# Holding the first stores back until the last weights are in, and moving pieces of statistics, in an eight-core layer kernel

## The chip, the cores and the metric

The kernel runs on the 8 cores of one Trainium2 chip. Every core works on its own 2,048 tokens and never talks to another core. The metric is the device time of the slowest core, in microseconds (us).

## The reference, cut to what matters

```python
x = u                                               # 2 x 8192 tokens, 4096 wide
x = x + s4(layernorm(x))                            # a causal convolution along the 4096 channels
xn = layernorm(x); xf = xn.reshape(-1, 4096)
scores = xf @ Wr.T                                  # 64 experts
gates = softmax(top_k(scores, 16))                  # the other 48 gates are zero
h = einsum('nd,krd->nkr', xf, A)                    # 64 experts x rank 16 = 1024 columns
out = einsum('nkr,kdr->nd', h * G[:, :, None], B)
x = x + out * 2.0
```

## The kernel before, in words

A core's tokens are eight groups (`NG`) of 256, and each group is 16 chunks (`NC`) of 256 channels, so a core has 128 chunks. A chunk is a tile of 128 partitions by 512 numbers (two halves of 128 channels, 256 tokens each) in `ring`, a ring of 21 slots (`R`). `At_sb` and `Bt_sb` hold the two weights A and B in bf16 for the whole run. B arrives during group 0 in eight DMAs `Bt_sb<-bt_in` that GpSimd issues, each with its own semaphore `btd[0]` to `btd[7]`; they read f32 and write bf16.

**What a group g goes through.** The layer norm before the convolution needs mean and variance of every token over all 4096 channels. They come from a second copy of the input with tokens on the partitions: 16 pieces `tokst<-u_tok` for each group, each a DMA and one `bn_stats` on VectorE (`vector_stat`, line 320). The pieces of groups 3 to 7 go through three buffers, those of group 2 through five (three in `tokst`, one each in `hs` and `hp`). A piece can be fetched when the statistic that used its buffer before is done, and SyncE issues these DMAs in one order with everything else that it issues. After the 16th piece `vector_ln1` and `vector_diag` make the scale, TensorE spreads it over the partitions (`tensor_bcast`, L609) and ScalarE copies it to `MbRb`. Then GpSimd normalises chunk by chunk, in two passes over it (`gpsimd_xn`, L1054 and L1056), TensorE convolves the chunk (`tensor_conv`, L760 to L774, with `state` carried from chunk to chunk), VectorE adds the result to the ring slot (`vector_x1`, L483) and ScalarE makes a bf16 copy (L918).

When all 16 chunks are there, TensorE does the scores (`tensor_scores`, L801) and the product with A in four parts (`tensor_h`, L789, banks 4 to 7). VectorE builds the gates (`vector_gate`) and then makes the four gated parts (`vector_hp(g, k)`, L551 and L557). TensorE transposes each part (`tensor_tr`, L813), ScalarE copies it to `HT` (`scalar_ht`, L943), and the **output pass** begins: for each of 16 output chunks 16 matmuls against B (`tensor_out`, L830), an addition on VectorE (`vector_y`, L487), and a store that ScalarE issues (`scalar_store`, L924). In group 0 the output chunks 2q and 2q+1 wait for `btd[q]`.

**How the groups overlap.** The output pass of group g is interleaved with the convolutions of group g+1: after output chunk i comes the convolution of chunk i-2 (i-9 in group 0, the list `LAG`). The first four convolutions (`FILL`) stand between the four transposes. What is left after the output pass (two chunks; nine, numbers 7 to 15, in group 1) is done in `conv_left`, interleaved with the product with A.

**Ring and stores.** A slot is loaded again when the store of its chunk has landed: `sync_refill(n)` on SyncE waits for the store of chunk n and then issues the load of chunk n+21. Chunks 16 to 20 are loaded ahead; the loads of chunks 21 to 31, still of group 1, wait for the stores of chunks 0 to 10 of group 0. Behind refill 10 SyncE has the five first pieces of group 2, then refills 11 to 15, then the other pieces of group 2.

**Where the statistics stand.** For each group g the pieces of group g+2 are spread over VectorE's order: `NPA[g]` ahead of the gates, `NPB[g]` inside the gated parts, in front of `vector_hp(g, 3)`, `NP2[g]` in the output pass, one with each of its last chunks, and the rest behind the last `vector_x1` of the next group. VectorE takes its instructions in order, so a piece that has not landed holds up all that is behind it:

```python
for k in range(4):
    vector_hp(v, g, k)
    if k == 2 and g + 2 < NG:
        for q in range(NPA[g], NPE[g]):
            vector_stat(v, 16 * (g + 2) + q)
```

Of the kernel before, what the change touches and what calls it, by code (L numbers as in the profile page):

```python
# [14 lines left out]
NG = 8  # L15
GT = 256
NC = 16
NCK = NG * NC
NDB = 32
XW = 322  # L20
R = 21
# [4 lines left out]


NPA = [0, 0] + [4] * (NG - 2)
NPB = [0] + [4] * (NG - 1)
NP2 = [0, 7] + [3] * (NG - 2)  # L30
NPE = [a + b for a, b in zip(NPA, NPB)]
FILL = 4
LAG = [9] + [2] * (NG - 1)
# [5 lines left out]
def build_nc():  # L39
# [115 lines left out]
    t_h, t_sc, gv, ga = sem("t_h"), sem("t_sc"), sem("gate_v"), sem("gate_a")  # L155
    v_hs, v_hp, t_tr, s_ht = sem("v_hs"), sem("v_hp"), sem("t_tr"), sem("s_ht")
    t_o, v_y = sem("t_o"), sem("v_y")
    s_wr, t_a1, v_a1 = sem("s_wr"), sem("t_a1"), sem("v_a1")

    IDF = identf.ap()  # L160
# [36 lines left out]
    def slot(n):  # L197
        return ring.ap()[:, (n % R) * 512:(n % R + 1) * 512]
# [71 lines left out]
        return 2 + n % NC if n >= NC and n % NC in (2, 3) else n % 2  # L270

    def out_bank(n):
        return 4 + (n + 2) % 4


    def conv_after(g, i):
# [202 lines left out]
    def vector_x1(v, n):  # L479
# [2 lines left out]
            wait_x(v, n)  # L482
        v.tensor_tensor(slot(n), slot(n), bank(cv_bank(n)), ALU.add).then_inc(v_x1, 1)  # L483

    def vector_y(v, n):
        v.wait_ge(t_o, n + 1)
        v.scalar_tensor_tensor(slot(n), bank(out_bank(n)), 2.0, slot(n), ALU.mult, ALU.add).then_inc(v_y, 1)  # L487
# [72 lines left out]
    def prog_vector(v):  # L560
# [10 lines left out]
        for g in range(NG):  # L571
            if g:
                for c in conv_left(g):
                    vector_x1(v, NC * g + c)

                    if g == 1 and c >= 9:
                        vector_stat(v, 32 + c - 9)
            if g + 1 < NG:
                for q in range(7 if g == 1 else NPE[g - 1] + NP2[g - 1] if g else 8, 16):
                    vector_stat(v, 16 * (g + 1) + q)  # L580
                vector_ln1(v, g + 1)
                vector_diag(v, g + 1)
# [11 lines left out]
            if g + 1 < NG:  # L594
                for c in range(FILL):
                    vector_x1(v, NC * (g + 1) + c)
            for i in range(NC):
                vector_y(v, NC * g + i)
                if g + 1 < NG:
                    for c in conv_after(g, i):  # L600
                        vector_x1(v, NC * (g + 1) + c)
                if g + 2 < NG and i >= NC - NP2[g]:
                    vector_stat(v, 16 * (g + 2) + NPE[g] + i - (NC - NP2[g]))

# [212 lines left out]
    def tensor_out(t, n):  # L817
# [14 lines left out]
                             skip_group_check=True)  # L832
        m.then_inc(t_o, 1)

    def prog_tensor(t):
        tensor_setup(t)
        for c in range(NC):
# [8 lines left out]
        for g in range(NG):  # L846
# [36 lines left out]
            if more:  # L883
                tensor_conv(t, NC * (g + 1) + 1)
                tensor_conv(t, NC * (g + 1) + 2)
            tensor_tr(t, g, 3)
            if more:
                tensor_conv(t, NC * (g + 1) + 3)
            for i in range(NC):
                tensor_out(t, NC * g + i)  # L890
                if more:
                    for c in conv_after(g, i):
                        tensor_conv(t, NC * (g + 1) + c)


    def scalar_ln1(a, g):
# [19 lines left out]
    def scalar_x1b(a, n):  # L916
        a.wait_ge(v_x1, n + 1)
        a.copy(x1b_chunk(n % NC), slot(n).rearrange("p (b t j) -> p b t j", b=2, t=2)).then_inc(s_x1, 1)  # L918

    def scalar_store(a, n):  # L920
        a.wait_ge(v_y, n + 1)
        if n >= NSTO:
            a.wait_ge(sty[n % NSTO], 16 * (n // NSTO))
        a.dma_start(out=y_out.ap()[n], in_=slot(n)).then_inc(sty[n % NSTO], 16)  # L924
# [78 lines left out]
    def prog_scalar(a):  # L1003
# [6 lines left out]
        for g in range(NG):  # L1010
# [23 lines left out]
            for i in range(NC):  # L1034
                cs = conv_after(g, i) if more else []
                for c in cs:
                    scalar_state(a, n1 + c)
                scalar_store(a, NC * g + i)
                for c in cs:
                    scalar_x1b(a, n1 + c)  # L1040

# [99 lines left out]
        y.dma_start(out=slot(n), in_=u_in.ap()[n]).then_inc(ldx[n % NLD], 16)  # L1141

    def sync_refill(y, n):
        y.wait_ge(sty[n % NSTO], 16 * (n // NSTO + 1))
        if n + R < NCK:
            sync_load(y, n + R)

# [125 lines left out]
```

## Time and profile before

| what | value |
|---|---|
| median of the runs | 710.96 us |
| the profiled execution's own time | 710.09 us |
| its span on the slowest core (core 0) | 708.5 us |
| spans of the eight cores | 701.4 to 708.5 us |
| TensorE busy (matmul) on core 0 | 671.6 us, 95% |
| VectorE, ScalarE, GpSimd busy | 53%, 25%, 45% |
| DMA moved, mean | 115.64 MB, 163 GB/s |

The span runs from a core's first instruction to its last; the profiled execution's own time is 1.6 us more than the longest span. Matmuls are pipelined and their ends are modelled, so the busy share of TensorE is not the share of its peak. The granted clock says how much of TensorE's full clock of 2.4 GHz the chip gave: 1.00 is that, 0.50 is 1.2 GHz.

### The profile page before, as it was taken

What the parts mean: (1) busy time and instruction counts of PE and PEld (TensorE: products, weight loads), DVE (VectorE), ACT (ScalarE), POOL (GpSimd) and SP (SyncE); (2) the same over time, 40 slices, a digit from 0 to 9 for tenths busy, and PEclk for the clock granted to TensorE, in tenths of its full rate; (3) what the DMA queues carried; (4) which work ended last, traced back from release to release, by engine and by line L of the source; (5) the groups of instructions that cost most, each with busy time, mean ns of one, the idle gap of its engine ahead of it and who ended that gap; (6) DMA issues with size and microseconds to landing.
All of it is one profiled execution on the core that took longest, in us unless ns stands there. A gap on an engine that the chain in (4) does not pass through costs nothing.

```text
span 708.5 us, 15269 instructions; the slowest of 8 cores (701.4 to 708.5 us)
## 1 busy us (share of the span) xinstructions
PE 671.6 (95%) x5045; PEld 486.1 (69%) x5084; DVE 374.6 (53%) x788; ACT 175.6 (25%) x399; POOL 319.2 (45%) x267
## 2 busy tenths in 40 slices
PE   7889899978989999899999999999999999999988
PEld 3766566854548855687668865786678765885577
DVE  4753575324674657455574646555664536451433
ACT  3623313013132311223131312232132313131100
POOL 0470144058175816186166806493348607581000
PEclk9999999989999999999999999999999999999999
DMA  7999999998416872476517661576238610650024
GB/s 216 218 169 169 312 181 166 205 285 273 149 61 202 235 217 61 133 219 203 162 60 247 189 206 48 157 228 207 91 111 242 198 63 1 210 178 16 1 90 149
DMA packets 54764, 115.64 MB, mean 163 GB/s; under 512 B 6112, under 2 KB 6432, under 8 KB 53536
## 3 DMA queue, kind: packets, MB, share of 16 engines
q1 hardware_dynamic: 31904, 64.33, 31.1%
q0 software_dynamic: 4352, 16.78, 14.7%
q10 hardware_dynamic: 18432, 33.56, 13.2%
q8 instruction: 43, 0.70, 0.4%
q14 instruction: 33, 0.27, 0.1%
HBM read 97.87 MB, written 33.55 MB: 185 GB/s over the span
## 4 chain that ended last, share of the span: by engine, by line
PE 70%; DMA 11%; DVE 10%; issue 5%; POOL 3%; ACT 1%; DVEq 1%; SPq 0%; POOLq 0%; ACTq 0%
PE B L830 28%; PE B L789 19%; PE B L801 5%; DMA tokst<-u_tok 4%; DMA y_out<-ring 4%; PE B L640 2%; DVE bns L320 2%; PE B L732 2%; DVE hs L551 2%; DVE hp L557 2%; PE B L762 2%; DMA ring<-u_in 2%; PE B L764 1%; PE B L763 1%; PE B L774 1%
## 5 line engine op out<-in xcount | busy, mean ns | idle before, releaser
L1054 POOL TENSOR_TENSOR xm<-ring,MbRb 128x512 f32<-128x512 f32 x112 | 145.7, 1301 | 234.1 <-ACT MbRb L906 120.5
L830 PE MATMUL B<-HT,Bt_sb 128*128 128x256 bf16 x2048 | 239.2, 276 | 6.7 <-DMA Bt_sb<-bt_in 5.7
L789 PE MATMUL B<-At_sb,X1B 128*128 128x512 bf16 x990 | 228.2, 380 | 4.2 <-ACT X1B L918 2.5
L830 PEld LDWEIGHTS B<-HT,Bt_sb 128*128 128x128 bf16 x2048 | 202.2, 99 | 34.5 <-issue 9.0
L789 PEld LDWEIGHTS B<-At_sb,X1B 128*128 128x128 bf16 x1024 | 99.1, 98 | 113.3 <-issue 8.4
L487 DVE SCALAR_TENSOR_TENSOR ring<-B,ring 128x512 f32<-128x512 f32 x128 | 88.4, 691 | 139.6 <-PE B L830 139.6
L1056 POOL TENSOR_TENSOR xnr<-xm,MbRb 128x512 bf16<-128x512 f32 x112 | 146.1, 1305 | 16.1
L483 DVE TENSOR_TENSOR ring<-ring,B 128x512 f32<-128x512 f32 x128 | 85.9, 684 | 58.1 <-PE B L774 57.3
L914 ACT CAST state<-B 128x256 bf16<-128x256 f32 x120 | 44.6, 372 | 205.4 <-PE B L771 101.2
L918 ACT CAST X1B<-ring 128x512 bf16<-128x512 f32 x128 | 77.1, 619 | 62.1 <-DVE ring L483 62.1
L320 DVE BATCH_NORM_STATS2 bns<-tokst 128x6 f32<-128x512 f32 x90 | 59.7, 687 | 46.0 <-DMA tokst<-u_tok 45.8
L801 PE MATMUL B<-X1B 128*128 128x194 bf16 x512 | 44.0, 246 | 0.0
L801 PEld LDWEIGHTS B<-X1B 128*128 128x128 bf16 x512 | 42.8, 97 | 1.7
L943 ACT COPY HT<-B 128x512 bf16<-128x512 bf16 x32 | 18.7, 585 | 82.8 <-PE B L813 82.8
L762 PE MATMUL B<-xnr,cm_T 128*128 128x256 bf16 x112 | 30.6, 273 | 3.1 <-POOL xnr L1056 3.0
L773 PE MATMUL B<-state,cm_O1T 128*128 128x256 bf16 x120 | 32.9, 274 | 0.0
L774 PE MATMUL B<-state,cm_O1T 128*128 128x256 bf16 x120 | 32.9, 274 | 0.0
L551 DVE SCALAR_TENSOR_TENSOR hs<-A1b,gcol,B 128x512 f32<-128x512 bf16 x32 | 23.8, 745 | 15.2 <-PE B L789 11.7
L771 PE MATMUL B<-state,cm_MtT 128*128 128x256 bf16 x112 | 30.7, 274 | 0.0
L764 PE MATMUL B<-xnr,cm_T 128*128 128x256 bf16 x112 | 30.7, 274 | 0.0
L763 PE MATMUL B<-xnr,cm_T 128*128 128x256 bf16 x112 | 30.6, 274 | 0.0
L557 DVE TENSOR_TENSOR hp<-hs,G_sb 128x512 bf16<-128x512 f32 x32 | 26.2, 819 | 5.8 <-DVE hs L551 5.4
(170 smaller groups left out, 490.6 us busy)
## 6 DMA issues: line engine op xcount, KB each, us to landing
y_out<-ring ACTq DMA_DIRECT2D x128, 256.0 KB, 2.9
ring<-u_in SPq DMA_DIRECT2D x112, 256.0 KB, 4.0
tokst<-u_tok SPq DMA_DIRECT2D x90, 256.0 KB, 3.6
At_sb<-at_in POOLq DMA_DIRECT2D x8, 1024.0 KB, 20.4
Bt_sb<-bt_in POOLq DMA_DIRECT2D x8, 1024.0 KB, 29.8
TOK<-u_tok SPq DMA_DIRECT2D x4, 1024.0 KB, 12.2
TK<-u_tok SPq DMA_DIRECT2D x4, 1024.0 KB, 12.9
wrst<-wrt_in SPq DMA_DIRECT2D x1, 1056.0 KB, 18.2
```

What stands on the lines that cost most here:

```text
L320: v.bn_stats(bns.ap()[:, 48 * t + 6 * p:48 * t + 6 * (p + 1)], src).then_inc(v_bn, 1)
L483: v.tensor_tensor(slot(n), slot(n), bank(cv_bank(n)), ALU.add).then_inc(v_x1, 1)
L487: v.scalar_tensor_tensor(slot(n), bank(out_bank(n)), 2.0, slot(n), ALU.mult, ALU.add).then_inc(v_y, 1)
L557: v.tensor_tensor(hp.ap()[:, 512 * (i % 2):512 * (i % 2 + 1)].rearrange("p (k r) -> p k r", r=16), hs.ap()[:, :].rearrange("p (k r) -> p k ...
L762: t.matmul(out[:, 0:GT], cm_T.ap()[:, 0:128], xn(n, 0), start=True, stop=(c == 0), skip_group_check=True)
L789: m = t.matmul(bank(4 + k), x1b_tile(d, ti), At_sb.ap()[:, d * 1024 + 512 * half:d * 1024 + 512 * (half + 1)], start=(d == 0), stop=(d == ...
L801: m = t.matmul(bank(3, 194 * ti, 194 * (ti + 1)), x1b_tile(d, ti), X1B.ap()[:, d * XW + 128 * ti:d * XW + 128 * ti + 194], start=(d == 0), ...
L830: m = t.matmul(bank(out_bank(n), GT * b, GT * (b + 1)), Bt_sb.ap()[:, 128 * w:128 * (w + 1)], HT.ap()[:, GT * kr:GT * (kr + 1)], start=(kr ...
L914: a.copy(state.ap()[:, ((c + 1) % 2) * GT:((c + 1) % 2 + 1) * GT], bank(2, 0, GT)).then_inc(s_st, 1)
L918: a.copy(x1b_chunk(n % NC), slot(n).rearrange("p (b t j) -> p b t j", b=2, t=2)).then_inc(s_x1, 1)
L1054: p.tensor_tensor(halves(xm.ap()), halves(slot(n)), MEANB, ALU.subtract).then_inc(g_xm, 1)
L1056: p.tensor_tensor(halves(out), halves(xm.ap()), RSTDB, ALU.mult).then_inc(g_xn, 1)
```

## The change

Four edits. (1) The first store of all, that of chunk 0, waits on ScalarE until `btd[7]` says that the last part of B has landed. (2) Statistics: three pieces instead of four stand in front of `vector_hp(g, 3)`, and four instead of three in the output pass (eight instead of seven in group 1). (3) In group 1's `conv_left` two pieces follow each late chunk where one did, so that 3 instead of 9 pieces are left behind the last chunk. (4) The last output pass: its first three chunks are split into a part that needs only half of `HT`, done around the last transpose (`tensor_out_part`), and a part that needs the rest; its banks are numbered so that these three use banks whose product with A is already consumed. The last chunk of all is made in two halves in two banks, with an addition and a store for each half (`tensor_out_last`, `vector_y_last`, `scalar_store_last`).

```diff
@@ -16,6 +16,7 @@
 GT = 256
 NC = 16
 NCK = NG * NC
+LAST = NCK - NC
 NDB = 32
 XW = 322
 R = 21
@@ -26,8 +27,8 @@
 
 
 NPA = [0, 0] + [4] * (NG - 2)
-NPB = [0] + [4] * (NG - 1)
-NP2 = [0, 7] + [3] * (NG - 2)
+NPB = [0] + [3] * (NG - 1)
+NP2 = [0, 8] + [4] * (NG - 2)
 NPE = [a + b for a, b in zip(NPA, NPB)]
 FILL = 4
 LAG = [9] + [2] * (NG - 1)
@@ -155,6 +156,7 @@
     t_h, t_sc, gv, ga = sem("t_h"), sem("t_sc"), sem("gate_v"), sem("gate_a")
     v_hs, v_hp, t_tr, s_ht = sem("v_hs"), sem("v_hp"), sem("t_tr"), sem("s_ht")
     t_o, v_y = sem("t_o"), sem("v_y")
+    t_oh, v_yh = sem("t_o_half"), sem("v_y_half")
     s_wr, t_a1, v_a1 = sem("s_wr"), sem("t_a1"), sem("v_a1")
 
     IDF = identf.ap()
@@ -270,7 +272,7 @@
         return 2 + n % NC if n >= NC and n % NC in (2, 3) else n % 2
 
     def out_bank(n):
-        return 4 + (n + 2) % 4
+        return 4 + (n + 2 if n < LAST else n) % 4
 
 
     def conv_after(g, i):
@@ -482,6 +484,17 @@
             wait_x(v, n)
         v.tensor_tensor(slot(n), slot(n), bank(cv_bank(n)), ALU.add).then_inc(v_x1, 1)
 
+
+    def vector_y_last(v):
+        n = NCK - 1
+        for b in range(2):
+            if b:
+                v.wait_ge(t_o, n + 1)
+            else:
+                v.wait_ge(t_oh, 1)
+            s = slot(n)[:, GT * b:GT * (b + 1)]
+            v.scalar_tensor_tensor(s, bank(out_bank(n) if b else 0, 0, GT), 2.0, s, ALU.mult, ALU.add).then_inc(v_yh, 1)
+
     def vector_y(v, n):
         v.wait_ge(t_o, n + 1)
         v.scalar_tensor_tensor(slot(n), bank(out_bank(n)), 2.0, slot(n), ALU.mult, ALU.add).then_inc(v_y, 1)
@@ -574,9 +587,10 @@
                     vector_x1(v, NC * g + c)
 
                     if g == 1 and c >= 9:
-                        vector_stat(v, 32 + c - 9)
+                        for q in range(max(0, 2 * c - 19), 2 * c - 17):
+                            vector_stat(v, 32 + q)
             if g + 1 < NG:
-                for q in range(7 if g == 1 else NPE[g - 1] + NP2[g - 1] if g else 8, 16):
+                for q in range(13 if g == 1 else NPE[g - 1] + NP2[g - 1] if g else 8, 16):
                     vector_stat(v, 16 * (g + 1) + q)
                 vector_ln1(v, g + 1)
                 vector_diag(v, g + 1)
@@ -595,6 +609,9 @@
                 for c in range(FILL):
                     vector_x1(v, NC * (g + 1) + c)
             for i in range(NC):
+                if NC * g + i == NCK - 1:
+                    vector_y_last(v)
+                    break
                 vector_y(v, NC * g + i)
                 if g + 1 < NG:
                     for c in conv_after(g, i):
@@ -832,6 +849,36 @@
                              skip_group_check=True)
         m.then_inc(t_o, 1)
 
+
+
+    def tensor_out_part(t, n, part):
+        c = n % NC
+        if part == 0:
+            t.wait_ge(s_ht, 4 * (NG - 1) + 3)
+        else:
+            t.wait_ge(s_ht, 4 * NG)
+        for b in range(2):
+            for kr in range(4 * part, 4 * part + 4):
+                w = 32 * bt_home(c // 2) + (c % 2) * 16 + b * 8 + kr
+                m = t.matmul(bank(out_bank(n), GT * b, GT * (b + 1)), Bt_sb.ap()[:, 128 * w:128 * (w + 1)],
+                             HT.ap()[:, GT * kr:GT * (kr + 1)], start=(b == 0 and kr == 0), stop=(kr == 7),
+                             skip_group_check=True)
+        if part:
+            m.then_inc(t_o, 1)
+
+
+    def tensor_out_last(t):
+        n, c = NCK - 1, NC - 1
+        t.wait_ge(v_y, n - 3)
+        for b in range(2):
+            for kr in range(8):
+                w = 32 * bt_home(c // 2) + (c % 2) * 16 + b * 8 + kr
+                m = t.matmul(bank(out_bank(n) if b else 0, 0, GT), Bt_sb.ap()[:, 128 * w:128 * (w + 1)],
+                             HT.ap()[:, GT * kr:GT * (kr + 1)], start=(kr == 0), stop=(kr == 7))
+            if b == 0:
+                m.then_inc(t_oh, 1)
+        m.then_inc(t_o, 1)
+
     def prog_tensor(t):
         tensor_setup(t)
         for c in range(NC):
@@ -883,14 +930,22 @@
             if more:
                 tensor_conv(t, NC * (g + 1) + 1)
                 tensor_conv(t, NC * (g + 1) + 2)
+            if not more:
+                tensor_out_part(t, LAST, 0)
+                tensor_out_part(t, LAST + 1, 0)
             tensor_tr(t, g, 3)
+            if not more:
+                tensor_out_part(t, LAST + 2, 0)
+                for i in range(3):
+                    tensor_out_part(t, LAST + i, 1)
             if more:
                 tensor_conv(t, NC * (g + 1) + 3)
-            for i in range(NC):
+            for i in range(0 if more else 3, NC if more else NC - 1):
                 tensor_out(t, NC * g + i)
                 if more:
                     for c in conv_after(g, i):
                         tensor_conv(t, NC * (g + 1) + c)
+        tensor_out_last(t)
 
 
     def scalar_ln1(a, g):
@@ -917,8 +972,19 @@
         a.wait_ge(v_x1, n + 1)
         a.copy(x1b_chunk(n % NC), slot(n).rearrange("p (b t j) -> p b t j", b=2, t=2)).then_inc(s_x1, 1)
 
+    def scalar_store_last(a):
+        n = NCK - 1
+        a.wait_ge(sty[n % NSTO], 16 * (n // NSTO))
+        for b in range(2):
+            a.wait_ge(v_yh, b + 1)
+            a.dma_start(out=y_out.ap()[n][:, GT * b:GT * (b + 1)], in_=slot(n)[:, GT * b:GT * (b + 1)]
+                        ).then_inc(sty[n % NSTO], 16)
+
     def scalar_store(a, n):
         a.wait_ge(v_y, n + 1)
+
+        if n == 0:
+            a.wait_ge(btd[7], 16)
         if n >= NSTO:
             a.wait_ge(sty[n % NSTO], 16 * (n // NSTO))
         a.dma_start(out=y_out.ap()[n], in_=slot(n)).then_inc(sty[n % NSTO], 16)
@@ -1035,7 +1101,10 @@
                 cs = conv_after(g, i) if more else []
                 for c in cs:
                     scalar_state(a, n1 + c)
-                scalar_store(a, NC * g + i)
+                if NC * g + i < NCK - 1:
+                    scalar_store(a, NC * g + i)
+                else:
+                    scalar_store_last(a)
                 for c in cs:
                     scalar_x1b(a, n1 + c)
 
@@ -1141,7 +1210,7 @@
         y.dma_start(out=slot(n), in_=u_in.ap()[n]).then_inc(ldx[n % NLD], 16)
 
     def sync_refill(y, n):
-        y.wait_ge(sty[n % NSTO], 16 * (n // NSTO + 1))
+        y.wait_ge(sty[n % NSTO], 16 * (n // NSTO + (2 if n == NCK - 1 else 1)))
         if n + R < NCK:
             sync_load(y, n + R)
 
```

## Rows read from the trace of the kernel before

**Rows 1.** Spans and clocks by core, the two longest
```profile
core 0: 708.5 us, clock 0.988
...
core 5: 708.5 us, clock 0.982
```

**Rows 2.** Chain of waits, core 0: start, length, what
```profile
148.72 10.63 DMA ring<-u_in
...
211.52 12.38 PE B L830 x112
...
290.62 14.02 PE B L830 x112
...
368.89 12.38 PE B L830 x112
...
446.97 12.35 PE B L830 x112
...
523.87 12.38 PE B L830 x112
575.94 5.33 PE B L801 x64
...
600.51 12.38 PE B L830 x112
...
675.53 29.79 PE B L830 x256
```

**Rows 3.** Timeline of GpSimd, chunks 25 and 31 of group 1
```profile
159.61 1.27 POOL L1054 TENSOR_TENSOR xm<-ring,MbRb 128x512 f32<-128x512 f32 x1 [4.89 <-DMA ring<-u_in]
...
177.97 1.27 POOL L1056 TENSOR_TENSOR xnr<-xm,MbRb 128x512 bf16<-128x512 f32 x1
```

**Rows 4.** DMA queue of B, 110 to 120 us: packets, MB, share
```profile
q0 software_dynamic: 433, 1.69, 104.0%
```

**Rows 5.** The same queue, 120 to 148.7 us
```profile
q0 software_dynamic: 869, 3.31, 73.6%
```

**Rows 6.** Stores' queue q10, loads' q1, loads issued, 150 to 154 us
```profile
q10 hardware_dynamic: 387, 0.70, 106.8%
q1 hardware_dynamic: 2, 0.00, 0.7%
...
ring<-u_in SPq DMA_DIRECT2D x3, 256.0 KB, 9.1
```

**Rows 7.** Loads issued, 140 to 148.7 us, last column us to landing
```profile
ring<-u_in SPq DMA_DIRECT2D x1, 256.0 KB, 6.8
```

**Rows 8.** Stores issued in the last 18 us of the span
```profile
y_out<-ring ACTq DMA_DIRECT2D x10, 256.0 KB, 2.1
```

**Rows 9.** Page, DMA issues of the whole run
```profile
ring<-u_in SPq DMA_DIRECT2D x112, 256.0 KB, 4.0
```

**Rows 10.** Timeline of TensorE: output chunk 14, scores of group 1
```profile
148.91 3.57 PE L830 MATMUL B<-HT,Bt_sb 128*128 128x256 bf16 x16 [4.53 <-DMA Bt_sb<-bt_in]
...
182.70 5.50 PE L801 MATMUL B<-X1B 128*128 128x194 bf16 x64
```

**Rows 11.** Timeline of VectorE, group 2's fourth piece in `vector_hp`
```profile
286.90 0.69 DVE L320 BATCH_NORM_STATS2 bns<-tokst 128x6 f32<-128x512 f32 x1 [3.24 <-DMA tokst<-u_tok]
```

**Rows 12.** Timeline of TensorE, group 2's last transpose
```profile
289.36 0.38 PE L813 MATMUL B<-identb,hp 128*128 128x128 bf16 x4 [2.49 <-DVE hp L557]
```

**Rows 13.** Timeline, start of the last output pass
```profile
672.54 0.58 ACT L943 COPY HT<-B 128x512 bf16<-128x512 bf16 x1 [0.93 <-PE B L813]
...
674.27 0.38 PE L813 MATMUL B<-identb,hp 128*128 128x128 bf16 x4 [1.88 <-DVE hp L557]
...
675.53 1.18 PE L830 MATMUL B<-HT,Bt_sb 128*128 128x256 bf16 x8 [0.88 <-ACT HT L943]
```

**Rows 14.** Timeline of VectorE, the last addition
```profile
705.41 0.69 DVE L487 SCALAR_TENSOR_TENSOR ring<-B,ring 128x512 f32<-128x512 f32 x1 [1.05 <-PE B L830]
```

**Rows 15.** Busy times in one stretch; granted clock is third from the end
```profile
675.50:679.20 3.70, 3.67 (x21) 2.82 (x22) 0.67 (x1) 0.00 (x0) 0.00 (x0) 0.61 0.00 0
```

## The prediction

> **What bounds the kernel now.** I read the spans by core first: two cores share the longest, and the eight lie close together, so there is no single bad core to mend [rows 1]. The chain of waits comes next. From the third group on it runs almost only through TensorE, and its starts of the output pass (the x112 and x256 rows) give the length of a group: 79.10, 78.27, 78.08, 76.90 and 76.64 us from group 1 to group 6 [rows 2]. Group 6 has no statistics left to make, so 76.64 us is the pace of TensorE's own work, and what the other groups have above it is stall. Ahead of group 1 the chain leaves TensorE: a ring load lands at 159.35 us (148.72 + 10.63), and from there GpSimd's two passes set the pace, seven chunks back to back from 159.61 to 179.24 us, 2.80 us each [rows 2, 3]. At the end the last output pass starts after two idle pieces of 1.88 and 0.88 us on TensorE [rows 13].
>
> **The first store waits for B.** At 120 us, 3.31 MB of B are still to come [rows 5]; alone, B moved 1.69 MB in 10 us [rows 4]. With no store or load beside it the rest takes 19.6 us, so it lands at about 140 us and not just before 148.9. TensorE's wait of 4.53 us ahead of output chunk 14 goes [rows 10], but that is worth nothing by itself: GpSimd sets the pace there. Behind the waiting store on ScalarE stand twelve more stores and the state copies from chunk 20 on; chunk 21's convolution, the first that could miss one, can't come before its load, so that costs nothing. The loads themselves are the price. SyncE's refills, and the statistics pieces behind them, start only when store 0 has landed: 140 + 2.1 [rows 8] = 142.1 us. GpSimd then has eleven chunks to do, 30.8 us. The load of chunk 21 is bounded by 4.0 us, the median of the run [rows 9], and by the 10.63 us of the load in the chain, issued into a backlog of stores [rows 2]; between them lie 6.8 us [rows 7] and 9.1 us [rows 6]. GpSimd would end at 176.9, 179.7, 182.0 or 183.5 us, against 179.24 now. The backlog will be like that of the last two middle rows, so I take 8 us: chunk 21 at 150.1, the end at 180.9, a **loss of 1.7 us** (from 2.3 gained to 4.3 lost). The later loads need only follow within 2.8 us of each other; the three of 150 to 154 us landed together enough for that [rows 6].
>
> The Trainium skill speaks of this place: the page "DMA: Bandwidth & Descriptors", section "Queues, rings and completion order", says that each DMA engine takes its queues in turn, so that a load would not have to wait for the stores in front of it in the other queue. The trace does not agree: from 150 to 154 us the stores' queue moved 0.70 MB and had the engines to 106.8%, and the loads' queue moved 0.00 MB, though three loads were issued [rows 6].
>
> **Two pieces with each late chunk of group 1, three in front of the fourth gated part.** From the start of the scores to the output pass group 1 takes 182.70 to 211.52 us, 28.82 us [rows 2, 10]; group 6, with the same TensorE work and no statistics in the way, takes 575.94 to 600.51, 24.57 us [rows 2]. Nine pieces behind the last chunk and the fourth piece inside the gated parts make the difference. Six of the nine move up beside GpSimd's pace: VectorE then has an addition and two pieces for each chunk, 3 x 0.69 = 2.07 us [rows 11, 14] under 2.80 [rows 3], which hides them. The three pieces left behind the last chunk, 2.1 us, and the scale behind them, end while TensorE still makes the scores (5.50 us [rows 10]); what is late next is TensorE itself. **Gain 4.25 us** (from 2 to 4.25: if the pieces land late they hold up the additions as well as the gates).
>
> In groups 2 to 5 the fourth piece is the one that has to be fetched in place, as there are only three buffers: in group 2 it waits 3.24 us for its DMA [rows 11], and TensorE stands idle for 2.49 us in front of the last transpose [rows 12]. After that idle time the output pass ran slower: 112 matmuls in 14.02 us where 12.38 is usual [rows 2]. Without that piece the fourth gated part waits for the product with A, as it does in group 6. The stalls above 76.64 us are 2.46 + 1.63 + 1.44 + 0.26 = **5.79 us gained**. The piece goes to the output pass, four pieces there: addition, addition, piece, 2.07 us, against an output chunk of 12.38 / 7 = 1.77 us [rows 2] and a convolution. SyncE's order shifts with it: one fetch fewer ahead of the loop, one more inside, behind a refill that waits for a store (2.1 us [rows 8]). With three buffers that fetch has two chunks' time, so I cost it at nothing; if it is late, VectorE waits in front of an addition, with two chunks of slack, 0 to 0.5 us a group.
>
> **The last output pass.** The half of `HT` that the first parts need is copied at 673.12 us (672.54 + 0.58), and TensorE is idle from 674.27 - 1.88 = 672.39. So some 0.9 us of idle time remain of 1.88 + 0.88; the 24 matmuls that move up (24 x 12.38 / 112 = 2.65 us) cover the rest, the VectorE work as well as the last copy. **Gain 1.86 us.** After the idle time now the granted clock is 0.61 over 3.7 us [rows 15]; 0.39 x 3.7 = 1.44 us are lost there. Group 1's output pass keeps its 12.38 us in [rows 2], behind a shorter stall. With 0.9 us of idle time I expect the full clock, **gain 1.44 us** (0 if it falls all the same). The halves at the end: the addition now takes 0.69 us [rows 14] and the store 2.1 [rows 8]. Half of each is the best, 0.35 and up to 0.3 us; a second store that queues behind the first the worst, 0.4 us lost. I take **0.3 us gained**.
>
> **The sum.** 1.7 - 4.25 - 5.79 - 1.86 - 1.44 - 0.3 = -11.9 us. The profiled execution took 710.09 us, 0.9 under the median of 710.96; less 11.9 that is 698.2. Core 5 has the same span as core 0 [rows 1], so the slowest of eight should lie by this too. **Forecast 698 us.** A measurement of this kernel can tell about 2% from no change, that is, below 696.7 or above 725.2 us.
>
> **The rivals.**
> - *The queues share.* Loads do move beside the stores, the first in 4.0 us [rows 9], and GpSimd ends at 176.9: 4.0 us better, **694 us**. For it: loads issued a little earlier landed in 6.8 us [rows 7]. Against it: 0.00 MB [rows 6]. One in five. The rule of the Trainium skill named above would give this outcome.
> - *The wait moves on.* The piece taken out of the gated parts is as late in the output pass, or ahead of the gates, and holds the additions for which TensorE waits: the 5.79 us stay, **704 us**. For it: piece after piece waits for its DMA, with three buffers. Against it: the output pass has slack on VectorE that the gated parts lack. One in eight.
> - *The held stores starve the loads, and it gets slower.* Place: 140 to 165 us. Thirteen stores of 0.262 MB are let go at once; at 0.70 MB in 4 us [rows 6] they take 19.5 us, and if no load moves until then, the first lands at 140 + 19.5 + 4.0 = 163.5 and GpSimd ends at 194.3, 13.4 us behind the forecast: **711 us**. It decides from a first load at about 162 us. Against it: the burst has the engines to itself at first, and loads did get through at 6.8 us [rows 7]. One in fourteen.
> - *The clock falls at the end all the same*: 699.5 us, inside the forecast's own spread.
>
> **How the numbers follow.** The forecast, with its first load between 6.8 and 10.6 us and the small terms either way (696 to 701 us), has 0.55; the queues share 0.20; the wait moves on 0.12; starved loads 0.07; 0.06 is for what I do not see. The range 693 to 705 us leaves out the starved loads, the unseen and the rims, under 0.2. Below 696.7 lie nearly all of the sharing case and a fifth of the forecast: 0.32 for faster by over 2%; slower by over 2% would take more than any one of these, 0.02; the rest, 0.66, is within.
>
> **What would show it.** In the profile after: no wait of TensorE for B ahead of output chunk 14 and the last of B at 140 us; chunk 21's first pass on GpSimd near 150 us and its last near 181 (146 and 177 if the queues share, 163 and 194 if loads starve). The output pass of group 1 at about 209 us, all later ones 76.6 us apart; one piece with a DMA wait no longer in front of `vector_hp(g, 3)`; x112 in 12.4 us everywhere and a clock of 1.00 at the start of the last pass. The prediction is wrong if the first load takes far from 8 us, or if some core keeps a gate that is late for its pieces.

## The result, and the profile after

The changed kernel takes 704.54 us (five runs, 702.37 to 706.11), the kernel before 709.53 us beside it: ratio 0.993, interval 0.9902 to 0.9958. A second measurement (after_again below) gave 0.9956 (0.9939 to 0.9973). So it is faster by 3 to 5 us, inside the 2% band, and less than half of the gain came that the forecast of 698 us had in it. Single executions far above the others, such as 767.78 us of the kernel before, are left out of the ratios and of the medians in the table of the experiments.

First the spans by core (six cores left out), against [rows 1], and under them the chain of waits of core 0, against [rows 2].

```profile
core 0: 703.3 us, clock 0.988
core 1: 696.7 us, clock 0.995
```

```profile
108.62 32.17 DMA Bt_sb<-bt_in
140.86 4.94 DMA y_out<-ring
145.87 8.95 DMA ring<-u_in
...
216.02 12.38 PE B L847 x112
...
292.66 12.38 PE B L847 x112
...
369.29 12.38 PE B L847 x112
...
445.96 12.35 PE B L847 x112
...
522.85 12.38 PE B L847 x112
...
599.48 12.38 PE B L847 x112
...
672.25 1.91 PE B L863 x16
```

The chain has a new start: last of B, then the held store, then the load behind it. From the output pass of group 1 on no DMA is in it and little but TensorE; the starts of the output passes are 76.64, 76.63, 76.67, 76.89 and 76.63 us apart. Each x112 row takes 12.38 us or less, where 14.02 stood once in [rows 2].

Marks of core 0, before from [rows 2] and [rows 1], after from the lines above:

| stretch | before | after | gain |
|---|---|---|---|
| start to the output pass of group 1 | 211.52 | 216.02 | -4.50 |
| from there to that of group 6 | 388.99 | 383.46 | 5.53 |
| from there to the end of the span | 107.99 | 103.82 | 4.17 |
| sum | 708.5 | 703.3 | 5.2 |

On this core the two later stretches gained about what was forecast (5.79 and 3.6 us); the first one, forecast to gain 2.55 us (4.25 less 1.7), lost 4.50. Those 7 us are the miss on core 0 (11.9 us forecast, 5.2 measured). So the timeline of core 0 in that stretch is read next, against [rows 3] and [rows 10].

```profile
142.36 1.91 PE L847 MATMUL B<-HT,Bt_sb 128*128 128x256 bf16 x16
...
155.07 1.26 POOL L1123 TENSOR_TENSOR xm<-ring,MbRb 128x512 f32<-128x512 f32 x1 [38.47 <-DMA ring<-u_in]
...
184.78 1.28 POOL L1125 TENSOR_TENSOR xnr<-xm,MbRb 128x512 bf16<-128x512 f32 x1
...
189.52 5.50 PE L818 MATMUL B<-X1B 128*128 128x194 bf16 x64
...
199.47 0.59 ACT L961 COPY MbRb<-B 128x512 f32<-128x512 f32 x1 [7.09 <-PE B L626]
...
200.34 0.20 ACT L996 ACTIVATE gcol<-gcol 128x2 f32<-128x2 f32 x1
...
200.66 0.95 DVE L539 SCALAR_TENSOR_TENSOR gcol<-m8a,gcol 128x2 f32<-128x2 f32 x1 [2.52 <-ACT gcol L996]
```

The wait for B is gone from TensorE's line. GpSimd takes chunk 21 at 155.07 us and then does eleven chunks without a pause, to 186.06; that is 30.99 us. The scores follow 3.46 us behind, as before. From scores to output pass it is 26.50 us (216.02 - 189.52): VectorE stands 2.52 us in the gates, because ScalarE copies `MbRb` for the next group ahead of its own gate steps, and that copy has waited 7.09 us for TensorE's broadcast.

Core 1, the fastest, has the same order with other times: the stores issued, the loads issued when store 0 has landed, the first and the last pass of GpSimd.

```profile
139.91 9.69 ACTq L990 DMA_DIRECT2D y_out<-ring  x13
...
142.10 15.73 SPq L1210 DMA_DIRECT2D ring<-u_in  x11
...
146.59 1.26 POOL L1123 TENSOR_TENSOR xm<-ring,MbRb 128x512 f32<-128x512 f32 x1 [32.99 <-DMA ring<-u_in]
...
175.65 1.31 DVE L322 BATCH_NORM_STATS2 bns<-tokst 128x6 f32<-128x512 f32 x2 [3.47 <-DMA tokst<-u_tok]
176.23 1.27 POOL L1125 TENSOR_TENSOR xnr<-xm,MbRb 128x512 bf16<-128x512 f32 x1
...
178.40 1.02 PE L806 MATMUL B<-At_sb,X1B 128*128 128x512 bf16 x4 [2.01 <-ACT X1B L973]
...
182.82 5.50 PE L818 MATMUL B<-X1B 128*128 128x194 bf16 x64
```

Here store 0 landed in about 2.2 us and its load in about 4.2, and GpSimd is done at 177.50, 8.6 us before core 0. But the scores follow 5.3 us behind it: the two pieces beside a late chunk waited 3.47 us for their DMAs, and with them the additions and TensorE. Over the eight cores GpSimd ends between 177.5 and 186.1 us, with a median of 180.1.

At the end the granted clock at the start of the last output pass (third number from the end of this row) is 1.00 where [rows 15] had 0.61:

```profile
672.20:675.90 3.70, 3.65 (x34) 3.11 (x35) 0.69 (x1) 0.59 (x1) 0.00 (x0) 1.00 0.00 0
```

### The profile page after: what moved, and what is told of

It reads as the page before. It is cut to its first block, busy times and chain, and to the rows that moved or that the text cites. A ratio compares the mean times of both kernels' runs of the same rounds, so it can differ in the third digit from the quotient of the medians.

```text
span 703.3 us, 15318 instructions; the slowest of 8 cores (696.7 to 703.3 us)
## 1 busy us (share of the span) xinstructions
PE 668.5 (95%) x5084; PEld 483.7 (69%) x5084; DVE 378.3 (54%) x789; ACT 175.8 (25%) x399; POOL 320.4 (46%) x267
## 4 chain that ended last, share of the span: by engine, by line
PE 74%; DMA 13%; POOL 7%; issue 2%; DVE 2%; SPq 1%; ACT 1%; POOLq 0%; DVEq 0%; ACTq 0%
PE B L847 27%; PE B L806 25%; PE B L818 6%; DMA Bt_sb<-bt_in 5%; DMA At_sb<-at_in 3%; POOL xm L1123 3%; DMA TK<-u_tok 2%; POOL xnr L1125 2%; POOL X1B L1136 2%; DMA TOK<-u_tok 2%; PE B L779 1%; PE B L780 1%; PE B L781 1%; PE B L786 1%; PE B L790 1%
## 5 line engine op out<-in xcount | busy, mean ns | idle before, releaser
L806 PE MATMUL B<-At_sb,X1B 128*128 128x512 bf16 x1024 | 232.4, 379 | 2.3 <-ACT X1B L973 2.3
L847 PE MATMUL B<-HT,Bt_sb 128*128 128x256 bf16 x1984 | 227.7, 273 | 0.0
L847 PEld LDWEIGHTS B<-HT,Bt_sb 128*128 128x128 bf16 x1984 | 194.0, 98 | 24.5 <-issue 1.7
L570 DVE TENSOR_TENSOR hp<-hs,G_sb 128x512 bf16<-128x512 f32 x32 | 28.4, 889 | 5.7 <-DVE hs L564 5.4
```

Source lines behind the costliest of these rows:

```text
L806: m = t.matmul(bank(4 + k), x1b_tile(d, ti), At_sb.ap()[:, d * 1024 + 512 * half:d * 1024 + 512 * (half + 1)], start=(d == 0), stop=(d == ...
L847: m = t.matmul(bank(out_bank(n), GT * b, GT * (b + 1)), Bt_sb.ap()[:, 128 * w:128 * (w + 1)], HT.ap()[:, GT * kr:GT * (kr + 1)], start=(kr ...
```

## The experiments

Two theories went in. A: the held first store makes the loss in front of group 1. B: the hold is neutral or better, and the two pieces per late chunk, which hold up the additions, make it. In the later runs the letters stand for what each text says. The runs were made in four sets, each on one chip beside runs of the kernel before there (712.74, 712.05, 708.84 and 712.58 us in sets 1 to 4), and each ratio is to these.

| set | kernel | median us | ratio (interval) |
|---|---|---|---|
| 1 | no_hold | 706.6 | 0.9907 (0.9873 to 0.9942) |
| 1 | hold_only | 718.43 | 1.0079 (1.005 to 1.0108) |
| 1 | one_piece | 709.71 | 0.9958 (0.9935 to 0.998) |
| 1 | hold_from_4 | 710.24 | 0.9964 (0.9942 to 0.9986) |
| 2 | four_in_hp | 714.72 | 1.0044 (1.0021 to 1.0067) |
| 2 | tail_only | 707.81 | 0.9941 (0.9917 to 0.9964) |
| 2 | early_bcast | 710.1 | 0.9972 (0.9949 to 0.9995) |
| 2 | nohold_one_early | 708.65 | 0.9945 (0.9925 to 0.9966) |
| 3 | after_again | 706.22 | 0.9956 (0.9939 to 0.9973) |
| 3 | nohold_one | 699.48 | 0.9863 (0.9834 to 0.9891) |
| 3 | nohold_gate_first | 699.82 | 0.9862 (0.9837 to 0.9887) |
| 3 | half_stores | 701.33 | 0.9888 (0.9864 to 0.9912) |
| 4 | no_hold_2 | 706.93 | 0.9925 (0.9901 to 0.9949) |
| 4 | one_piece_2 | 709.63 | 0.9952 (0.9931 to 0.9973) |
| 4 | nohold_one_2 | 704.37 | 0.9881 (0.9854 to 0.9907) |
| 4 | nohold_one_gate | 705.09 | 0.989 (0.9857 to 0.9924) |

**no_hold**: the changed kernel without the wait.

```diff
-        if n == 0:
-            a.wait_ge(btd[7], 16)
```

> The changed kernel without the wait of the first store; all else stays. Theory A, the held stores are the loss (GpSimd starts chunk 21 later than it could and ends later): GpSimd's last pass of group 1 ends at 176 to 179 us on all cores instead of 177.5 to 186.1, TensorE waits for B ahead of output chunk 14 for 4 to 5 us again at no cost, and the time falls by 2 to 5 us, to 700 to 702 us. Theory B, the hold is neutral or a gain and the pieces in front of the additions are the loss: no faster than the changed kernel, 704 to 707 us.

GpSimd ended at 175.0 to 180.4 us on the eight cores, but the scores began 4.3 to 10.6 us behind it. The timeline of core 3, the slowest, shows why:

```profile
177.07 1.26 POOL L1122 TENSOR_TENSOR xnr<-xm,MbRb 128x512 bf16<-128x512 f32 x1
178.71 1.33 DVE L322 BATCH_NORM_STATS2 bns<-tokst 128x6 f32<-128x512 f32 x2 [5.05 <-DMA tokst<-u_tok]
...
181.48 1.86 PE L806 MATMUL B<-At_sb,X1B 128*128 128x512 bf16 x4 [4.24 <-ACT X1B L973]
...
187.55 5.50 PE L818 MATMUL B<-X1B 128*128 128x194 bf16 x64
```

GpSimd is done at 178.33, and a pair of pieces that landed 5 us late keeps the addition, the bf16 copy and TensorE waiting. With the hold out of the way the pieces are the limit, at nearly the same place. The time decides nothing between the theories: 0.9907 here and 0.9925 in set 4 lie a little under the changed kernel's 0.993 and 0.9956, which are from other sets, and the intervals overlap.

**hold_only**: the kernel before, with the wait alone added.

> The kernel before with the wait of the first store alone. Theory A: GpSimd's last pass of group 1 ends 1 to 7 us later than in the kernel before, and the time goes up by 1 to 5 us, 711 to 714 us. Theory B: B lands at 140 us instead of 148.7, nothing is lost, 707 to 710 us.

It is slower by 0.79%, some 5.6 us, a little more than theory A said. The chain of core 6, the slowest:

```profile
111.04 33.28 DMA Bt_sb<-bt_in
144.39 4.73 DMA y_out<-ring
149.19 9.37 DMA ring<-u_in
```

It is the new start of the changed kernel's chain on core 0, step by step, with nothing else of the change in it. GpSimd ended at 180.1 to 189.8 us, against 176.2 to 179.2 in the kernel before: every core was late, those with an early first store too, as B landed at 142 to 145 us.

**one_piece**: the changed kernel with one piece per late chunk, nine behind the last.

```diff
-                        for q in range(max(0, 2 * c - 19), 2 * c - 17):
-                            vector_stat(v, 32 + q)
+                        vector_stat(v, 32 + c - 9)
...
-                for q in range(13 if g == 1 else ...
+                for q in range(7 if g == 1 else ...
```

> The changed kernel with one piece of statistics with each late chunk of group 1 and nine behind the last one, as before. Theory A: the nine pieces make the gates late again, scores to output pass 28 to 29 us instead of 26.5, while GpSimd's end to the scores shortens from 4.8 to 3.5 us; 705 to 706 us. Theory B, the two pieces hold up the additions and so the chunks: 702 to 703 us.

No piece holds an addition now (3.5 us from GpSimd's end to the scores on all cores), and scores to output pass is 26.8 to 28.2 us. With the hold kept that wins nothing.

**hold_from_4**: the first four stores go at once, the fifth waits for B (`n == 4` in the wait).

> The changed kernel with the wait for B at the store of chunk 4 instead of chunk 0: the first four stores, and with them the loads of chunks 21 to 24, go early. Theory A: GpSimd does four chunks while B still comes, B lands 2 to 6 us later than in the changed kernel (143 to 147 us), GpSimd ends at 176 to 178 us, 699 to 701 us. Theory B: no difference to the changed kernel, 704 us.

GpSimd took chunk 21 at 139 to 143 us again, but ended at 178.7 to 186.2, no earlier than in the changed kernel, and the scores began 3.5 to 10.7 us behind it: four loads ahead of the hold bring nothing (theory B).

**four_in_hp**: the changed kernel with the old split of the pieces (`NPB` 4, `NP2` 7 and 3).

> The changed kernel with the old split of the statistics: four pieces among the gated products of each group from the second on, one fewer behind the additions. Theory A (my second term, 5.79 us over four groups, is real): the output passes of groups 3 to 7 start 1.4 to 1.6 us later each than in the changed kernel, the fillings of PE take 14.0 again in place of 12.4, and the time is 4 to 6 us over that of the changed kernel, ratio to before 0.999 to 1.002. Theory B (the fourth piece was hidden beside TensorE and the gain between group 2 and 7 came from somewhere else): the starts stay 76.6 apart and the ratio stays at 0.993.

Theory A. Chain of core 0:

```profile
217.50 12.38 PE B L847 x112
...
604.90 12.38 PE B L847 x112
```

From group 1 to group 6 that is 387.40 us against 383.46, so 3.94 us; VectorE waits for the fetched piece again (2.56 us in group 2). Part of this is core 0's own: on the cores with no further wait the stretch is 386.3 us here as in the kernel before, and 383.46 in the changed kernel, so the split by itself is worth 2.84 us. The 14.0 us filling did not come back. The time rose by more than this, since the output pass of group 1 came later too (215 to 219 us over the cores).

**tail_only**: the kernel before with the last output pass of the change.

> The kernel before with the rearranged last pass alone. Theory A: the end alone gives what the marks of the changed kernel show behind the last scores, 51.9 in place of 56.1, so 3.6 to 4.2 us, ratio 0.994 to 0.995; everything up to the last output pass stays as before. Theory B (the last pass was limited by stores, and what looks like its gain came from the starts of the groups): the stretch behind the last scores stays near 56 and the ratio is 1.00.

Theory A: 712.05 - 707.81 = 4.2 us by the medians. Core 0 reaches the output pass of group 6 at 599.92, has its end 104.0 us later, and the clock is 1.00.

**early_bcast**: the broadcast moved in front of the sixteen h steps of group 1.

```diff
-            if g == 1:
-                tensor_h(t, g, 2, 0, 16)
...
-            tensor_h(t, g, 2, 16 if g == 1 else 0, NDB)
+            tensor_h(t, g, 2, 0, NDB)
```

> The changed kernel with the broadcast of the next group's mean and deviation put directly behind the scores of the first group, the sixteen h steps that stood ahead of it now behind it. Theory A (ScalarE's copy of that broadcast stands ahead of its gate steps, and VectorE's 2.52 us wait for them is why the first group took 26.5 and not 24.6 from scores to output pass): that wait goes, the stretch is 24.7 to 25.2, the time 1.3 to 1.8 us lower, ratio to before 0.990 to 0.992. Theory B (TensorE's own queue ahead of the transposes is what sets it, with the wait beside it): TensorE, which idled 1.43 us there, gives at most that, the stretch stays at 26 and the ratio at 0.993.

Core 2, ScalarE's copy and the gate step of VectorE that had waited 2.52 us:

```profile
195.85 0.59 ACT L959 COPY MbRb<-B 128x512 f32<-128x512 f32 x1 [2.65 <-PE B L626]
...
197.86 0.14 DVE L539 SCALAR_TENSOR_TENSOR gcol<-m8a,gcol 128x2 f32<-128x2 f32 x1
```

The wait is gone and the stretch is 24.73 us on this core (24.7 to 26.0 on all), so theory A holds for the wait. The time shows nothing of it: B landed at 142 to 145 us in this run, and on core 4 the held store and its load took 5.33 and 9.33 us, which puts GpSimd's end at 189.5.

**nohold_one_early**: no wait, one piece per late chunk, and the early broadcast.

> The changed kernel with the wait of the first store taken out, one piece of statistics with each late chunk in place of two, and the broadcast directly behind the scores. Theory A (two limits lie over each other: the hold delays GpSimd, and without it the two pieces delay the additions, so that taking out one alone gives 2 us or nothing): with both out GpSimd ends at 176 to 180, the scores start 3.5 us behind it on every core, the output pass of the first group starts near 208 and the time is 5 to 8 us under that of the changed kernel, ratio to before 0.982 to 0.987. Theory B (the transfers of all cores together set the end of this stage, whatever the order): the scores start no earlier than in the changed kernel on the slowest core, and the ratio is 0.990 to 0.993.

Theory A failed here, by a fault of the combination. With nine pieces behind the last chunk the broadcast is late, and TensorE, which has the h steps behind it now, stands still. Core 7, the broadcast, and the busy times of 190 to 195 us (TensorE's first, clock 0.61):

```profile
193.07 2.05 PE L625 MATMUL B<-hs,onesf 128*128 128x512 f32 x2 [6.12 <-DVE hs L349]
```

```profile
190.00:195.00 5.00, 1.93 (x3) 0.74 (x4) 3.57 (x23) 0.51 (x2) 0.00 (x0) 0.61 0.60 93
```

GpSimd did end at 176 to 182 us and the scores came 3.5 us behind; scores to output pass took 28 to 33 us.

**after_again**: the changed kernel, on the chip of the next three.

> The changed kernel itself, on the chip of the other three, so that they are compared on one chip. Both theories: ratio 0.993, as in its first measurement; if it lies near 0.997, the runs with a held first store differ from chip to chip by the time at which the last of B lands (140 to 142 in the first, 142 to 145 in the four-in-hp and early-broadcast runs).

0.9956, between the two. B landed at 141 to 143 us, and core 0 had store and load of 5.59 and 9.19 us.

**nohold_one**: no wait, one piece per late chunk, the h steps where they were: edits (2) and (4) alone.

> The changed kernel without the wait of the first store and with one piece of statistics per late chunk, nine behind them: the fourth piece and the last pass alone remain of the change. Theory A (the hold with its two pieces gains nothing, the gain of the change is that of the other two parts, 4.2 for the three fillings and 4.2 at the end, less what varies in the second group): ratio 0.988 to 0.990, so 2 to 3 us under the changed kernel. Theory B (the hold with two pieces is worth the 2 us by which it shortens the way from scores to output pass in the first group, and is paid with as much before it): the same as the changed kernel, 0.992 to 0.994.

It beats both kernels: 706.22 - 699.48 = 6.7 us under the changed kernel on the same chip, and the intervals do not touch. Core 6, its slowest, GpSimd's first passes of chunks 21, 22 and 23, and the scores:

```profile
139.90 1.27 POOL L1119 TENSOR_TENSOR xm<-ring,MbRb 128x512 f32<-128x512 f32 x1 [23.40 <-DMA ring<-u_in]
...
145.13 1.27 POOL L1119 TENSOR_TENSOR xm<-ring,MbRb 128x512 f32<-128x512 f32 x1 [2.55 <-DMA ring<-u_in]
...
148.83 1.27 POOL L1119 TENSOR_TENSOR xm<-ring,MbRb 128x512 f32<-128x512 f32 x1 [1.03 <-DMA ring<-u_in]
...
180.92 5.50 PE L817 MATMUL B<-X1B 128*128 128x194 bf16 x64
```

GpSimd starts 15.2 us before core 0 of the changed kernel and pauses for loads between its chunks; it still ends earlier, at 174.9 to 179.3 us over the cores. The 6.7 us are more than the 2 to 3 of theory A; the ratio of set 4 (0.9881) lies in its range.

**nohold_gate_first**: the changed kernel without the wait (two pieces kept), and in group 1 ScalarE's gate steps ahead of the copy.

```diff
-                scalar_mbrb(a, g + 1)
+                if g != 1:
+                    scalar_mbrb(a, g + 1)
             scalar_gate(a, g)
+            if g == 1:
+                scalar_mbrb(a, g + 1)
```

> The changed kernel without the wait of the first store, and in the first group ScalarE's gate steps put ahead of its copy of the next group's mean and deviation. Theory A (that copy is what holds the gate): VectorE's wait of 2.5 us for the gate steps goes, the first group takes 24.7 to 25.3 from scores to output pass in place of 26.5, and the ratio is 0.987 to 0.989, where the same kernel with the old order gave 0.991. Theory B (TensorE's queue ahead of the transposes holds them anyway): 26 us and 0.990 to 0.991.

```profile
182.68 5.50 PE L818 MATMUL B<-X1B 128*128 128x194 bf16 x64
...
191.21 0.14 DVE L539 SCALAR_TENSOR_TENSOR gcol<-m8a,gcol 128x2 f32<-128x2 f32 x1
...
192.63 0.59 ACT L961 COPY MbRb<-B 128x512 f32<-128x512 f32 x1 [0.41 <-PE B L626]
...
207.62 0.60 PE L847 MATMUL B<-HT,Bt_sb 128*128 128x256 bf16 x4
```

Theory A: on core 4 the copy now comes behind the gate step, which waits for nothing, and the stretch is 24.94 us, on all cores within 0.02. No run of no_hold stood beside it on this chip, so no more than the 1.5 us of the stretch is shown as the worth of the order. This kernel, which keeps the two pieces, is as fast as nohold_one, which does not (0.9862 and 0.9863).

**half_stores**: the changed kernel, which stores only the left half of the columns of group 0's output tiles; the right half is left out.

> The changed kernel with only the left half of the columns of each output tile of the first group stored; the right half of those outputs is left out (2.1 MB fewer to store behind the hold). Theory A (the order counts: a held store, then the load behind it, then 31 us of GpSimd's work in order): the first store lands 1 to 2.5 us earlier and the load behind it as much earlier as it shared with the other stores, GpSimd ends 2 to 4 us earlier, ratio 0.988 to 0.990. Theory B (the sum of the bytes counts: 2.1 MB at the 0.23 to 0.32 MB per us that a core moved between 140 and 170 are 7 to 9 us): the loads and the pieces all land 6 to 9 us earlier by the end of the stage, no additions wait for pieces, and the output pass of the first group starts 6 us earlier, ratio 0.982 to 0.985.

Theory A's numbers: GpSimd ended at 176.1 to 181.3 us (179 to 188 in after_again), and the ratio is 0.9888. One sign of theory B came as well: the scores began 3.5 us behind GpSimd on every core (3.5 to 6.3 in after_again), so no addition waited for a piece. Order and bytes are not parted by this run, as the first store itself is half as large in it. Core 3, stores, loads and chunk 21:

```profile
139.76 6.94 ACTq L991 DMA_DIRECT2D y_out<-ring  x13
141.61 9.74 SPq L1213 DMA_DIRECT2D ring<-u_in  x11
145.14 1.26 POOL L1126 TENSOR_TENSOR xm<-ring,MbRb 128x512 f32<-128x512 f32 x1 [30.18 <-DMA ring<-u_in]
```

**no_hold_2, one_piece_2 and nohold_one_2**: the three once more, on one chip, to part the two halves.

> The kernel no_hold once more (the changed kernel without the wait of the first store, two pieces per late chunk kept), beside the kernels with the other half and with neither. Theory A (each half has a cost of its own): between the changed kernel and the one with neither, ratio 0.989 to 0.991. Theory B (only the hold costs; the pieces pay for what they delay by the shorter way from scores to output pass): the same as the kernel with neither, 0.986 to 0.988.

> The kernel one_piece once more (the changed kernel with the wait of the first store kept and one piece per late chunk). Theory A (each half has a cost of its own): 0.991 to 0.993, better than the changed kernel. Theory B (only the hold costs, and the pieces are free or a gain behind it): the same as the changed kernel or slower, 0.994 to 0.997.

> The kernel nohold_one once more (neither the wait nor the two pieces; the fourth piece and the last pass alone remain), as the point from which the other two are counted. Both theories: ratio 0.985 to 0.988.

From the kernel with neither, the hold costs 709.63 - 704.37 = 5.3 us, and the intervals do not touch; the two pieces cost 706.93 - 704.37 = 2.6 us, with intervals that overlap. Both together, in set 3 on another chip, cost 6.7. One_piece_2 came out as theory B had it (0.9952), no_hold_2 outside both: so the hold has a cost of its own, the pieces' own cost is likely but not settled, and behind the hold no further cost of theirs is shown. In one_piece_2 the first store landed in 2.1 to 2.4 us on all cores, but B at 143.7 to 145.6 us, and GpSimd ended at 182.3 to 185.9 (176.7 to 180.8 in nohold_one_2).

**nohold_one_gate**: nohold_one with ScalarE's order of nohold_gate_first.

> The kernel nohold_one with ScalarE's gate steps of the first group ahead of its copy of the next group's mean and deviation. Theory A (ScalarE's copy holds the gate in this kernel too): the first group takes 25 to 26 us from scores to output pass in place of 26.8 to 28.1, and the ratio is 0.983 to 0.985. Theory B (here the nine pieces behind the additions set that stretch, and the gate steps come late by them): 27 to 28 us as before and the ratio of nohold_one.

Theory B: 27.0 to 29.5 us from scores to output pass, and no gain. With nine pieces behind the last chunk it is they that are late, not ScalarE.

## Why the prediction was wrong, point by point

**The first store waits for B: the step that failed.** The forecast had B at 140 us, store 0 in 2.1, the load in 8, chunk 21 at 150.1 and GpSimd's end at 180.9, a loss of 1.7 us. In the traced execution B at 140.86 was right, and for the median core so was the end (180.1). But the time is that of the slowest of eight cores: there store 0 took 4.94 us and its load 8.95, and GpSimd ended at 186.06, 6.8 us later than before. The 2.1 us came from the tail [rows 8], where ten stores follow each other at TensorE's pace; it was right for seven cores (2.1 to 2.5 us), though thirteen stores are let go at once here, and wrong for the eighth. With the load at its upper end (10.63) and the store still at 2.1 the sum had 4.3 us lost; set 4 and hold_only measured 5.3 to 5.6. In those runs a second size was off, the landing of B: 142 to 146 us where 140 was forecast, and in one_piece_2 this alone made the end late. Every us of either goes straight into the end, as GpSimd's eleven chunks follow without a pause (30.99 us on core 0), where the kernel without the hold starts at 140 us and spends its delay in pauses between the chunks. half_stores agrees: less in the burst, an earlier end.

**Two pieces with each late chunk: 4.25 us forecast, no gain in time shown.** On core 0, where GpSimd was late in any case, the stretch from scores to output pass did get 2.32 us shorter (28.82 to 26.50) and nothing was lost ahead of it; so its 7 us of miss are 5.1 by the hold and 1.9 here. On the other seven cores the scores began 3.8 to 5.3 us behind GpSimd (3.5 to 4.3 before). That 2.07 us lie under 2.80, "which hides them", is right for VectorE's own time and wrong for the pieces' DMAs: VectorE takes its instructions in order, and a pair that lands 5.05 us late stops the additions (no_hold, core 3). The bound "if the pieces land late they hold up the additions" was there, and I priced it from 2 us of gain upward; it reaches below nothing. Of the stretch from scores to output pass, forecast at 24.57, 26.5 us was measured on every core: "what is late next is TensorE itself" missed ScalarE's copy of `MbRb`. With that order changed it is 24.94 (nohold_gate_first) or 24.73 to 26.0 (early_bcast).

**The fourth piece: 5.79 us forecast, 5.53 measured on core 0, and that by luck.** The stalls that the sum took were those of core 0, which had the longest such stretch of all: over the eight cores it fell from 387.7 to 384.6 us in the mean, 3.1 us, and on the cores with no further wait from 386.30 to 383.46, 2.84 us. So the term was about twice too large. What it had beside the split are waits that fall differently on each core and run. On core 4 such a wait stays in group 2, the last piece ahead of the gates:

```profile
270.08 0.69 DVE L322 BATCH_NORM_STATS2 bns<-tokst 128x6 f32<-128x512 f32 x1 [2.97 <-DMA tokst<-u_tok]
...
280.97 0.44 PE L830 MATMUL B<-identb,hp 128*128 128x128 bf16 x4 [2.21 <-DVE hp L570]
```

It cost that core 4 us (28.78 from scores to output pass where 24.73 is usual).

**The last output pass: 3.6 us forecast, 4.17 measured**, 4.2 by tail_only, clock at 1.00 as expected. Cores 2, 6 and 7 of the kernel before had the clock at 1.00 there already and took 106.4 us for this stretch where core 0 took 108.0; so 1.6 us of the gain are the clock's, forecast at 1.44.

**The rivals.** "The queues share" was half right. On core 1, from 142.1 to 146.2 us, the loads' queue moved 0.27 MB beside 1.07 MB of stores (DMA queues, packets, MB and share), where [rows 6] had 0.00:

```profile
q10 hardware_dynamic: 588, 1.07, 83.1%
q1 hardware_dynamic: 148, 0.27, 17.6%
```

And in the kernel before itself the four us of [rows 6] were not the rule; from 155 to 159 us, core 0:

```profile
q1 hardware_dynamic: 484, 0.89, 61.8%
q10 hardware_dynamic: 313, 0.57, 39.2%
```

Loads begin late and then share; core 0 of the changed kernel had its first load 9 us after the issue. The rule of the Trainium skill ("DMA: Bandwidth & Descriptors", section "Queues, rings and completion order"), that the engines take their queues in turn, agrees with core 1 and with this later stretch; [rows 6] speak against it, and no run here tells what holds the loads at first. "The starved loads" did not come: no first load was near 162 us. A wait for pieces did come, though not the one that "The wait moves on" had priced: it stands in front of the additions of group 1 and belongs to edit (3).

The measured sum of edits (2) and (4) alone, 708.84 - 699.48 = 9.4 us in set 3 and 712.58 - 704.37 = 8.2 in set 4, is near the forecast of 9.4 (5.79 + 3.6), but it is made up otherwise: 4.2 at the end, some 3 by the split, and some 2 in group 1 from scores to output pass (27.6 us in the mean of nohold_one's cores, 29.7 before). The change has these 8 to 9 us and, by set 3, gives back 6.7 of them with its edits (1) and (3).

## What to carry to other kernels

Price a step that waits for single transfers by the slowest of the cores and not by a usual time: here the first store took 2.1 to 2.5 us on seven cores and 4.94 on the one that set the time. Read a stall on all cores before its removal is counted as gain; of 5.79 us read on one core some 3 were common to all. Where work then follows without a pause, each us of the first transfer's delay is a us of the end. Before work that depends on a DMA is put in front of critical work on an in-order engine, compare its landing times with the gap; its own duration under the gap says nothing.

## What the runs showed of the hardware, unexpected

In the burst behind B most first stores landed in 2.1 to 2.5 us, and a few later, up to 5.6 us (core 0 in after and after_again, core 4 in early_bcast and core 6 in hold_only in 4.7 to 5.6), though all cores had the same work. The load behind these four took 8.95 to 9.4 us. The traces show what goes with it. Core 0 of the changed kernel, DMA queues from 142.1 to 146.2 us, and in the second line one packet that core 1 does not have there:

```profile
q10 hardware_dynamic: 665, 1.21, 88.2%
q8 instruction: 1, 0.02, 1.8%
```

A packet of the queue that the profile calls "instruction" falls between the issue of store 0 and its landing, and one of the store issues of ScalarE takes 1.58 us there, where their median is 0.42. In the eight runs that hold the first store there are 64 cores: in ten of them such a packet falls into that time, and store 0 took 2.7 to 5.6 us; in the other 54 none does, and it took 2.5 us at most. No run moved the packet, so that it is the cause is not shown. In the other four executions of the result another core was the slowest (3, 4, 3 and 1), and there is no trace of these.

Why B landed at 140 to 143 us in the first measurement and in set 3, and at 142 to 146 in the held kernels of the other sets, stays open.
